# A two-layer transformer kernel on eight cores: loads and projection groups of the start re-ordered, causal mask added on TensorE

## The diff under test

The 16 q/k groups of block 1 leave the start and run four to a period in periods 0 to 3, as later blocks' groups do. The start keeps 24 groups, its v groups ordered by weight half. The loads of tiles 4 to 8 wait for q/k weight chunks 2, 5, 8, 11 and 14, those of tiles 9 and 10 for the second half of the v weights; the output weights wait for tiles 7 and 8. Statistics, normalising and turning of tiles 4 to 7 move between the groups. In layer 1 the causal mask is no longer added by VectorE in PSUM ahead of the row maximum: two more matmuls a unit (identity times mask, 128 columns) add it to the scores in PSUM. The load of `tri` has a semaphore of its own, and the sum of the router's weights moves to the end of period 0.

```diff
@@ -33,7 +33,7 @@
     blk, j = n // 4 + 1, n % 4
-    r = [("qk", blk, 4 * j + i) for i in range(4)] if n >= 4 else []
+    r = [("qk", blk, 4 * j + i) for i in range(4)]
     if n < 28:
@@ -91,11 +91,8 @@
 
-START_QK = [("qk", 0, g) for g in range(4)]
-for _i in range(12):
-    START_QK += [("qk", 1, _i), ("qk", 0, 4 + _i)]
-START_QK += [("qk", 1, g) for g in range(12, 16)]
-START_GROUPS = START_QK + [("v", t, hf) for t in range(4) for hf in range(2)]
+START_QK = [("qk", 0, g) for g in range(16)]
+START_GROUPS = START_QK + [("v", t, hf) for hf in range(2) for t in range(4)]
 ORDER = list(START_GROUPS)
@@ -310,6 +307,7 @@
         s_const, s_idf, s_idb = sem("s_const"), sem("s_idf"), sem("s_idb")
+        s_tri = sem("s_tri")
         s_wqk = [sem(f"s_wqk{g}") for g in range(16)]
@@ -344,8 +342,8 @@
         s_fc = sem("s_fc")
-        s_su, s_mx, s_nm, s_exp, s_pv, s_fden, s_fon = (
-            sem("s_su"), sem("s_mx"), sem("s_nm"), sem("s_exp"), sem("s_pv"),
+        s_su, s_nm, s_exp, s_pv, s_fden, s_fon = (
+            sem("s_su"), sem("s_nm"), sem("s_exp"), sem("s_pv"),
             sem("s_fden"), sem("s_fon"))
@@ -398,8 +396,12 @@
             def load_x(m):
+                if 4 <= m < 9:
+                    e.wait_ge(s_wqk[3 * m - 10], 16)
+                elif 9 <= m < 11:
+                    e.wait_ge(s_wv[1], 16)
                 if 8 <= m < 11:
-                    e.wait_ge(s_g, GI[("qk", 1, 8)] + 1)
+                    e.wait_ge(s_xln, 3)
                 elif m >= 11:
@@ -485,13 +487,15 @@
 
-                if g < 6:
-                    e.wait_ge(s_x0[(1, 3, 4, 5, 6, 7)[g]], 16)
+                if g < 3:
+                    e.wait_ge(s_x0[g + 1], 16)
                 e.dma_start(out=wa.c(g * 1024, 1024), in_=aqk[g]
...
                             ).then_inc(s_wv[hf], 16)
+            e.wait_ge(s_x0[7], 16)
+            e.wait_ge(s_xl[2], 16)
             e.dma_start(out=wo.c(0, 8192), in_=awo[:, :]).then_inc(s_wo, 16)
@@ -552,7 +556,7 @@
                 if m == 0:
-                    e.wait_ge(s_const, 96)
+                    e.wait_ge(s_const, 80)
                 gsp.up(e.tensor_scalar(idc.c(at, 1), g, 1.0, 0.0, ALU.mult, ALU.add))
@@ -928,29 +932,33 @@
             x_stats(0)
-            for m in range(1, 8):
+            for m in range(1, 4):
                 x_stats(m)
...
                     keep_turned(m - 2)
-            x_shift(7)
-            phi(START_QK[0])
-            keep_turned(6)
-            phi(START_QK[1])
+            x_shift(3)
+            keep_turned(2)
+            keep_turned(3)
+            for i, key in enumerate(START_QK):
+                phi(key)
+                if i in (5, 8, 11, 14):
+                    x_stats(4 + (i - 5) // 3)
+                if i in (6, 9, 12, 15):
+                    x_shift(4 + (i - 6) // 3)
+                if i in (9, 12, 15):
+                    keep_turned(4 + (i - 9) // 3)
             keep_turned(7)
-            for key in START_QK[2:]:
-                phi(key)
             x_stats(8)
-            e.wait_ge(s_const, 96)
-            e.reduce_sum(sumw.c(0, 1), wbc.c(0, 1024), mybir.AxisListType.X
-                         ).then_inc(s_init, 1)
+            e.wait_ge(s_tri, 16)
             for n in range(NT):
...
                     keep_selected(n + 7)
-                for key in [k_ for k_ in period_groups(n - 1) if k_ in PHI][3:]:
-                    phi(key)
+                if n >= 1:
+                    for key in [k_ for k_ in period_groups(n - 1) if k_ in PHI][3:]:
+                        phi(key)
                 if n + 8 < 32:
@@ -991,6 +999,10 @@
                     phi(key)
+                if n == 0:
+                    e.wait_ge(s_const, 80)
+                    e.reduce_sum(sumw.c(0, 1), wbc.c(0, 1024), mybir.AxisListType.X
+                                 ).then_inc(s_init, 1)
 
@@ -1001,10 +1013,6 @@
                 both = score_pair[u % 2][:, 0:1024].rearrange("p (a b) -> p a b", b=512)
-                e.tensor_tensor(both[:, :, w - 128:w], both[:, :, w - 128:w],
-                                mask.ap(0, (0, 2), (1, 128)), ALU.add
-                                ).then_inc(s_mx, 1)
-                e.wait_ge(s_mx, u + 1)
                 e.tensor_reduce(nm.c(k, 2), both[:, :, 0:w], mybir.AxisListType.X,
@@ -1299,19 +1307,21 @@
             x_root(0)
-            for m in range(1, 8):
+            for m in range(1, 4):
                 x_root(m)
                 x_norm(m - 1)
-                if m == 7:
-                    evict(START_GROUPS[0])
-            x_norm(7)
-            for i, key in enumerate(START_GROUPS[1:]):
+            x_norm(3)
+            for i, key in enumerate(START_GROUPS):
                 evict(key)
...
                     e.dma_start(out=tri.c(0, 384), in_=c_tri[:, 0:384]
-                                ).then_inc(s_const, 16)
+                                ).then_inc(s_tri, 16)
                     e.dma_start(out=idc.c(0, 160), in_=c_idc[:, :]).then_inc(s_const, 16)
                     e.dma_start(out=identf.c(0, 128), in_=c_idf[:, :]).then_inc(s_idf, 16)
+                if i in (6, 9, 12, 15):
+                    x_root(4 + (i - 6) // 3)
+                if i in (7, 10, 13, 16):
+                    x_norm(4 + (i - 7) // 3)
             x_root(8)
@@ -1319,25 +1329,20 @@
                     ao_root(n - 1)
-                if n >= 4:
-                    evict(groups[0])
+                evict(groups[0])
                 if 24 <= n < 28:
...
                     x1_square(n - 1)
-                if n >= 4:
-                    evict(groups[1])
-                    evict(groups[2])
+                evict(groups[1])
+                evict(groups[2])
                 if 24 <= n < 28:
...
                 state_copy(n)
-                rest = groups[3 if n >= 4 else 0:]
-                if n < 4:
-                    evict(rest[0])
                 turned_o(n)
-                for key in rest[1 if n < 4 else 0:]:
+                for key in groups[3:]:
                     evict(key)
@@ -1678,14 +1683,11 @@
                 group(key)
-                if i == 0:
-                    turn_x(4)
-                    turn_x(5)
-                if i in (1, 2):
-                    turn_x(5 + i)
+                if i in (9, 12, 15, 18):
+                    turn_x(4 + (i - 9) // 3)
             for n in range(NT):
                 groups = period_groups(n)
-                qks = groups[:4] if n >= 4 else []
+                qks = groups[:4]
                 scores_A(n, 0)
@@ -1727,12 +1729,20 @@
                     wait_evicted(e, ("qk", 9, 8 + pair))
+                if u == 0:
+                    e.wait_ge(s_const, 80)
                 for i in range(2):
-                    ins = e.matmul(
+                    e.matmul(
                         score_bank[u % 2][i][:, 0:128 * (qt + 1)],
...
                         qk.ap(qk_at(b, False, 0, pair), (1024, qt + 1), (1, 128),
-                              p0=64 * i, n=64), start=True, stop=True)
+                              p0=64 * i, n=64), start=True, stop=False,
+                        skip_group_check=True)
+                for i in range(2):
+                    ins = e.matmul(
+                        score_bank[u % 2][i][:, 128 * qt:128 * (qt + 1)],
+                        identb.c(0, 128), mask.c(0, 128), start=False, stop=True,
+                        skip_group_check=True)
                 ins.then_inc(s_su, 1)
```

## What the kernel has to compute

```python
# x: (16, 2048, 1024) float32; per core 2 sequences of 2048 tokens
def layer0(x, w_qkv, w_out):                 # causal linear attention, 16 heads of 64
    q, k, v = split_heads(x @ w_qkv.T)
    q, k = elu(q) + 1, elu(k) + 1
    for t in range(L):                       # running state per head
        S = S + outer(k[t], v[t]); z = z + k[t]
        o[t] = (q[t] @ S) / max(z . q[t], 1e-6)
    return o @ w_out.T

def layer1(x, w_router, ...):                # 512 of 2048 tokens are picked
    idx = top_k(x @ w_router, 512)
    xs = x[idx]; h = rmsnorm(xs, g1)
    att = softmax(where(triu(ones, 1), -inf, q @ k.T / 8))     # causal, 512 x 512, 16 heads
    a = (att @ v) @ W_out.T
    h2 = rmsnorm(xs + a, g2)
    x[idx] = xs + a + (silu(h2 @ W1.T) * (h2 @ W2.T)) @ W3.T
    return x

x = x + layernorm(layer0(layernorm(x), ...))
x = x + layernorm(layer1(layernorm(x), ...))
```

## The kernel as it stood

| | before |
|---|---|
| time, median of 3 | 1121.57 us |
| time of the profiled execution | 1119.91 us |
| its span, slowest core (core 2) | 1118.4 us |
| spans of the eight cores | 1112.0 to 1118.4 us |
| PE busy | 961.8 us (86%) |
| VectorE (DVE) busy | 708.1 us (63%) |
| ScalarE (ACT) busy | 572.0 us (51%) |
| granted TensorE clock, core 2 | 0.952 of full speed |

### One profiled run, no edit

How to read it: one execution, slowest core, us unless ns; L and a number is a source line. 1 busy time by engine, 2 the same in 40 slices (tenths; PEclk the granted TensorE clock), 3 DMA queues, 4 the chain that set the end, 5 groups by cost and what they waited for, 6 DMA issues and landing times.

```text
span 1118.4 us, 22434 instructions; the slowest of 8 cores (1112.0 to 1118.4 us)
## 1 busy us (share of the span) xinstructions
PE 961.8 (86%) x6612; PEld 481.9 (43%) x6724; DVE 708.1 (63%) x1592; ACT 572.0 (51%) x1199; POOL 248.8 (22%) x597
## 2 busy tenths in 40 slices
PE   2998689999999999999989882788487799999993
PEld 1444345545545455454444441444233344444441
DVE  5434668888889899988877766565555210332443
ACT  4664447667666676675645434565555343332211
POOL 2000113323323233233444231100100030140101
PEclk9999789999999999999999995899799799999997
DMA  8992345445356454343557546566873269661011
GB/s 209 167 208 57 98 124 140 109 128 143 105 124 149 108 124 123 93 107 105 138 118 148 138 78 150 118 102 117 161 100 59 47 94 163 96 138 64 38 57 57
DMA packets 135206, 128.62 MB, mean 115 GB/s; under 512 B 106118, under 2 KB 106630, under 8 KB 134320
## 3 DMA queue, kind: packets, MB, share of 16 engines
q1 hardware_dynamic: 116688, 76.60, 28.0%
q0 software_dynamic: 17824, 50.33, 23.9%
q10 hardware_dynamic: 576, 0.24, 0.1%
HBM read 114.56 MB, written 20.97 MB: 121 GB/s over the span
## 4 chain that ended last, share of the span: by engine, by line
PE 67%; DVE 12%; issue 9%; ACT 7%; DMA 3%; DVEq 1%; POOL 0%; ACTq 0%; POOLq 0%; SPq 0%
PE pj L1474 18%; PE pj L1532 13%; PE pj L1482 9%; PE pOO L1562 8%; PE pj L1516 3%; PE pj L1805 3%; PE pXY L1549 2%; PE pOO L1805 2%; PE pXY L1805 2%; DMA arena<-arena 1%; DVE arena L1008 1%; ACT arena L1356 1%; PE pOO L1621 1%; DVE arena L710 1%; DVE arena L764 1%
## 5 line engine op out<-in xcount | busy, mean ns | idle before, releaser
L1474 PE MATMUL pj<-arena 128*128 128x512 bf16 x1236 | 288.0, 381 | 10.9 <-issue 3.2
L1474 PEld LDWEIGHTS pj<-arena 128*128 128x128 bf16 x1280 | 119.5, 98 | 145.0 <-issue 11.3
L1532 PE MATMUL pj<-arena 128*128 128x512 bf16 (+1 forms) x686 | 159.4, 388 | 12.6 <-ACT arena L1236 7.1
L1482 PE MATMUL pj<-arena 128*128 128x512 bf16 x630 | 152.8, 389 | 1.8 <-issue 0.9
L1562 PE MATMUL pOO<-arena 128*128 128x512 bf16 x484 | 116.1, 380 | 6.6 <-issue 3.2
L764 DVE TENSOR_TENSOR arena<-pXY,arena 128x512 bf16<-128x512 f32 x128 | 82.1, 684 | 53.0 <-PE pXY L1549 52.2
L1532 PEld LDWEIGHTS pj<-arena 128*128 128x128 bf16 (+1 forms) x704 | 68.1, 99 | 97.0 <-issue 22.0
L753 DVE SCALAR_TENSOR_TENSOR arena<-arena 128x512 bf16<-128x512 f32 x128 | 85.9, 687 | 32.7 <-ACT arena L1195 32.7
L1482 PEld LDWEIGHTS pj<-arena 128*128 128x128 bf16 x640 | 61.7, 100 | 70.7 <-issue 6.9
L1114 DVE TENSOR_TENSOR arena<-arena 128x512 bf16<-128x512 f32 (+1 forms) x44 | 30.4, 692 | 91.0 <-ACT arena L1243 89.0
L1194 ACT ACTIVATE arena<-pj 128x512 f32<-128x512 f32 x128 | 76.0, 594 | 19.6 <-PE pj L1474 17.9
(11 more groups left out here) (192 smaller groups left out, 1556.6 us busy)
## 6 DMA issues: line engine op xcount, KB each, us to landing
arena<-x_in SPq DMA_DIRECT2D x64, 512.0 KB, 4.2
out<-arena SPq DMA_DIRECT2D x32, 512.0 KB, 2.9
arena<-w POOLq DMA_DIRECT2D x23, 256.0 KB, 5.5
arena<-w POOLq DMA_DIRECT2D x10, 512.0 KB, 5.8
arena<-w POOLq DMA_DIRECT2D x5, 1024.0 KB, 22.8
arena<-aqk POOLq DMA_DIRECT2D x16, 256.0 KB, 10.3
arena<-fqk POOLq DMA_DIRECT2D x16, 256.0 KB, 7.2
arena<-av POOLq DMA_DIRECT2D x2, 1024.0 KB, 26.4
```

What stands on the lines that cost most here:

```text
L1474: r = e.matmul(dst[:, 0:512], wa.c(key[2] * 1024 + k * 128, 128), xlnT.c(base + k * 512, 512), start=(k == 0), stop=(k == 7))
L1482: r = e.matmul(dst[:, 0:512], xlnT.c(base + k * 512 + (key[1] % 4) * 128, 128), wa.c(16384 + key[2] * 4096 + k * 512, 512), start=(k == 0) ...
L1532: r = e.matmul(dst[0:m, 0:512], src.c(a + k * m, m), xlnT.c(b * 4096 + k * 512, 512), start=(k == 0), stop=(k == 7))
```

## On the chip

The kernel now needs 2.7% less time.

| | before | after |
|---|---|---|
| time, median of all four executions | 1122.56 us | 1091.23 us |
| time, median without the one slow execution | 1121.57 us | 1091.23 us |
| ratio without it, 95% interval | | 0.973, 0.9695 to 0.9768 |
| span of the profiled execution, slowest core | 1118.4 us | 1094.1 us |
| median of the eight cores' spans | 1116.7 us | 1088.4 us |

A forecast was written before the change was run, and what follows sets the result against it. TensorE bounds the start, waits between engines the periods; after the change loads pace the start. 32 - 6 - 2 = 24 us, plus 3 for the mask: 1121.6 - 24 - 3 gives 1094 us, range 1086 to 1103.

The forecast's parts named there:

- The start by loads: Start: loads now set the pace; v weights land near 60 us, four v groups (7 us) follow, start ends at about 67.5.
- the 80 us in which the DMA engines were full: Start: DMA engines nearly full to about 80 us; output weights and two tiles, about a quarter, come behind the v weights.
- the term of the start: Start: ends at about 67.5 us instead of 99.7, a gain of 32 us.
- Period 0 and its collisions: Period 0: four groups make it 16.7 us, 6 given back; output weights, tiles 9 and 10, first transposes collide, 2 us.
- the sum of 8: Period 0: 6 us given back for its four groups plus 2 us for colliding transfers.
- Periods 1 to 3: Periods 1 to 3: as long with q/k groups as without, 16.8 us; 21 us of matmuls fill idle time, clock stays up.
- the term that was mis-sized: Layer 1 units: mask add 27 us on VectorE, only partly on the path; added matmuls cost TensorE 7; net gain 3 us.

## Afterwards

### Why the prediction was right, and where it was off

**The forecast.** It was 1094 us, with 1086 to 1103 as the range; measured were 1091.2 us, ratio 0.973 (0.9695 to 0.9768), from 1121.6 us.

**The main cause** is the shorter start. Sixteen of its 40 projection groups, 28 us of TensorE, moved into periods that were idle enough to take most of them. On the median of the eight cores the first scores come at 69.1 us instead of 96.8, 27.7 us earlier, and period 0 takes 6.1 us back. With the mask left on VectorE the kernel took 1098.6 us against 1123.9 us of the kernel before, so this part alone is worth 25.3 us, against 30.3 us of the whole change. The mask's move is the second cause: on top of the new start it took the kernel from 1098.6 to 1091.2 us.

**The start by loads.** The prediction said that the loads, not TensorE, would set the pace, that the v weights would land near 60 us and that the start would end at 67.5 us. They landed at 60.4 us on the slowest core and the start ended at 67.5 to 71.1 us over the cores. That they would land near 60 came true, but in part by luck. The prediction got it by taking the output weights and two tiles out of the 80 us in which the DMA engines were full; but in the kernel before the v weights had landed at 58.7 us already, with the output weights in flight beside them. The gain that the prediction took, 32 us, was that of core 2, the slowest before, which went from 99.7 to 67.8; the median core gained 27.7, because five of the eight cores had ended the old start at 96.4 to 96.9 us. So the term of the start was 4 us too large.

**The waits of the loads.** The prediction gave them no price of their own, and they have one. With the groups moved but the old waits of the loads the kernel took 1102.0 us, 10.7 us more (8.3 by the ratios), and the start ended at 79.7 us. In the kernel before, tiles 8 to 10, the first transposes of k and the constants stood behind a wait for a group that has now left the start; without the new waits tiles 8 to 10 go out at 17 us instead of 67, and the v weights land at 69.4 and 76.9 us. In the kernel before, which issued them at the same time, they had landed at 52.3 and 58.7. The new waits thus bring the v weights no earlier than before; they keep the moved groups from setting free what delays them. The Trainium skill, page "DMA: Bandwidth & Descriptors", section "Queues, rings and completion order", says that each DMA engine goes round-robin among the queues that have work for it; by that rule a transfer slows as soon as other queues are filled. The trace agrees: the same two transfers took 23.4 and 29.3 us from issue to landing in the kernel before and 40.7 and 47.7 us with the other queue filled. No run separates the tiles, the transposes and the constants.

**Period 0 and its collisions.** The prediction took back 6 us for the four groups and 2 us for transfers that collide. Period 0 took back 6.1 us in all, so the sum of 8 was 2 us too large, and its split was wrong: with the old waits of the loads, where tiles 8 to 10 were long loaded, period 0 with its four groups took 14.5 us on every core, against 11.5 on the median core before. So the groups cost about 3 us and the late transfers about 3 more. The collision is there: the first transpose of k took 19.5 us from issue to landing beside the output weights, where the median transpose of that line takes 3.7 us. With it issued ahead of tiles 9 and 10, period 0 fell from 17.6 to 15.3 us but the kernel stayed at 1091.7 us, as VectorE then waited for tile 9, which took 17.8 us. Periods 1 to 3 pay nothing for it: together they took 50.0 us on every core, after 48.5 to 50.9 before. Periods 1 to 31 as a whole grew by 2.6 us on the median core. That lies mostly at their end, where the last output projection took 5.3 us on core 0 of the changed kernel and 3.6 on core 2 before; 0.9 us of it come back ahead of layer 1.

**Periods 1 to 3.** The prediction said that their q/k groups would fill idle time and the clock would stay up. In the kernel before TensorE was busy 12.0 us of a 16.7 us period at a granted clock of 0.80; after, 16.3 us of 16.6 at 1.00. So 21 us of matmuls, 12 groups, went in without making these periods longer. The Trainium skill, page "TensorE: Matmul & The Clock Gate", Part 1, says that the clock has two levels, 1.2 GHz when idle and 2.4 GHz when busy. The 0.80 of the old periods is a mixture of the two, as the chain of the kernel before shows within its period 2 (start, us, what):

```profile
138.07 3.10 PE pj L1482 x7
142.00 1.73 PE pj L1482 x8
```

These are two groups of eight matmuls (one record of the first is missing). The first, 2.4 us behind a wait of 3.9 us for VectorE, took 3.1 us, the second 1.7 us. The lower level alone, a granted clock of 0.50, showed in the run with the old waits of the loads, in 10 us of which TensorE waited 5.8 us for weights.

**The mask: the term that was mis-sized.** The prediction counted 3 us net, by charging TensorE the whole 7 us of the added matmuls and VectorE only a part of the 27 us taken off. Alone, the mask's move was worth 11.4 us (1112.5 against 1123.9 us), and in the changed kernel the units became 7.7 us shorter. Neither half of the sum held. With the mask added twice by TensorE, 128 matmuls more, the 64 units took no longer (215.4 us against 217.1). And with an operation of 409 ns that nobody waits for put on VectorE in each unit, they kept their time (215.9 us), while with the mask itself on VectorE they took 223.4 us. So it was latency in the loop of scores, row maximum, exponentials and next scores, and not the amount of work on either engine. One unit of each kernel shows it, each with four key tiles. Before (start, us, engine, line):

```profile
759.58 0.39 PE L1731 MATMUL pOO<-arena 64*128 64x512 bf16 x2
...
760.15 0.43 DVE L1004 TENSOR_TENSOR pOO<-pOO,arena 128x256 f32<-128x256 f32 x1 [1.22 <-PE pOO L1731]
...
760.68 1.22 DVE L1008 TENSOR_REDUCE arena<-pOO 128x2 f32<-128x1024 f32 x1
```

After:

```profile
740.72 0.39 PE L1735 MATMUL pOO<-arena 64*128 64x512 bf16 x2
...
741.04 0.29 PE L1742 MATMUL pOO<-arena 128*128 128x128 bf16 x2
...
741.50 1.22 DVE L1016 TENSOR_REDUCE arena<-pOO 128x2 f32<-128x1024 f32 x1 [1.96 <-PE pOO L1742]
```

From the first scores matmul to the row maximum it is 1.10 us before and 0.78 us after, 0.32 us less; over 64 units that would be 20 us if all lay on the path, and 7.7 to 9.5 us were seen. Over all 64 units the mean of this distance, waits of VectorE included, is 1.90 us before and 1.39 us after on the median core, and 1.41 us with the operation that nobody waits for. How much of it is on the path was not measured by itself. That the whole forecast came out only 3 us too high is in part luck: the start's term was 4 us too large, and the mask's nearly 5 us too small.

### What to carry to other kernels

Price an operation by where it stands: one inside a loop between engines is worth its latency, also when neither engine is full, and the engine that takes it over may pay nothing where it waits in that stretch, as here. When work leaves a start that hid its loads, find out which transfer becomes the next bound, and which waits leave together with the work: what they held back needs a new wait, or it goes out beside that transfer. Take a stage's gain from the median core, not from the slowest one.

### What the runs showed of the hardware

- A transpose by DMA can hold the queue that issues it: the issuing instruction took 14.4 us in the changed kernel (DMA share 1.03 in that stretch) and 35.2 us with the old waits of the loads, against a median of 1.35 us. What stood behind it in that queue was issued after it. Full DMA engines alone do not do it: with the old waits an earlier transpose was issued in 1.52 us at a DMA share of 1.06. What tells the two apart is open.
- How far cores that run the same program lie apart depends on the loads: with the old waits the start ended between 77.5 and 86.8 us over the eight cores, with the new ones between 67.5 and 71.1 us.
- Two accumulating matmuls of 128 columns added 0.3 us or less behind the scores, and 128 more of them in the 64 units could not be seen in the time of these units.
